# Message pass of a relational graph layer: the one-hot tiles made by VectorE, four at a time, with the node numbers in PSUM

## The diff under test

GpSimd's block is dropped. VectorE copies the node numbers into a PSUM bank once, and then, at the head of each iteration of its loop, makes the four one-hot tiles of a lot with one comparison of 128x512 elements, with both operands read as broadcasts. `over` is the helper that repeats each element of a column P times.

```diff
--- before.py
+++ after.py
@@ -2070,6 +2070,7 @@
         hot_made, scaled, mixed, product, added, fixed, turned, placed = k.begin(
             "hot_made", "scaled", "mixed", "product", "added", "fixed", "turned", "placed")
         filled, brow_made, chained, x_back = k.begin("filled", "biased", "dve", "x_loaded")
+        iota, (iota_laid,) = k.psum[BANK_V][:, 0:P], k.begin("carried")
         LAST = SCHUNKS - 1
         gate, brow = t["gate"], t["b_row"][:, 0:F]
         size = lambda b: min(Q, TILES - b * Q)
@@ -2085,17 +2086,6 @@
             return weight[g % 2][:, col:col + 1]
 
         with k.nc.Block() as block:
-            @block.gpsimd
-            def _(e):
-                e.wait_ge(*placed.at(1))
-                for i in range(LOTS):
-                    if i >= NH:
-                        e.wait_ge(*product.at(i - NH + 1))
-                    for n in range(Q):
-                        m = e.tensor_scalar(hot[i % NH][:, n * P:(n + 1) * P], c["node_iota"][:, :],
-                                            ed["local"][:, i * Q + n:i * Q + n + 1], None, ALU.is_equal)
-                    m.then_inc(*hot_made.up())
-
             @block.sync
             def _(e):
                 for b in range(FULL):
@@ -2186,11 +2176,19 @@
                 soft.mend_vector(e)
                 soft.mend_group_vector(e, 0, fixed)
                 e.wait_ge(*placed.at(1))
+                e.tensor_copy(iota, c["node_iota"][:, :]).then_inc(*iota_laid.up())
+                e.wait_ge(*iota_laid.at(1))
                 for i in range(LOTS + 1):
                     if i < LOTS:
                         g, where = group_of(i * Q)
                         if where == FIX and g + 1 < SGROUPS:
                             soft.mend_group_vector(e, g + 1, fixed)
+                        if i >= NH:
+                            e.wait_ge(*product.at(i - NH + 1))
+                        e.tensor_tensor(
+                            hot[i % NH][:, 0:Q * P].rearrange("p (t n) -> p t n", n=P),
+                            iota.unsqueeze(1).to_broadcast([P, Q, P]),
+                            over(ed["local"][:, i * Q:(i + 1) * Q], P), ALU.is_equal).then_inc(*hot_made.up())
                     if i < FULL:
                         if where == 0:
                             e.wait_ge(*placed.at(g + 1))
```

## What the kernel has to compute

```python
alpha = alpha / denom[seg]
msg = (xl_e.reshape(E, H, C) * alpha[..., None]).reshape(E, HC)
agg = jax.ops.segment_sum(msg, seg, num_segments=N * R).reshape(N, R, H, C)
h_rel = agg.mean(axis=2) + bias
gw = jax.nn.softmax(gate)
h_msg = jnp.einsum('r,nrc->nc', gw, h_rel)
```

## The kernel as it stood

| what | value |
|---|---|
| time, median of 3 runs | 8074.86 us (8072.14 to 8080.34) |
| the profiled execution | 8083.27 us, span 8081.4 us |
| VectorE (DVE) busy in the span | 4954.4 us, 61% |
| GpSimd (POOL) busy in the span | 5452.5 us, 67% |
| TensorE (PE) busy in the span | 4591.5 us, 57% |
| ScalarE (ACT) busy in the span | 1892.6 us, 23% |
| the one-hot comparisons on GpSimd (line 2095) | 832, from 6103.9 to 6867.3 us |

### Its profile

One profiled execution on the slowest core, in us unless ns is written; L12 is line 12 of the kernel. 1 busy time (PEld: TensorE's weight loads), 2 busy tenths in 40 slices (PEclk: granted clock), 3 DMA queues, 4 the chain that ended last, 5 costly groups with the idle time before them and its releaser, 6 DMA issues. The chain is left out here.

```text
span 8081.4 us, 86320 instructions
## 1 busy us (share of the span) xinstructions
PE 4591.5 (57%) x20103; PEld 3072.2 (38%) x20222; DVE 4954.4 (61%) x18680; ACT 1892.6 (23%) x4901; POOL 5452.5 (67%) x5731
## 2 busy tenths in 40 slices
PE   3343452444443444459788888878884566433343
PEld 3333332444433444434333333333334556333333
DVE  4333362444453444477688888888888998533334
ACT  0000031222222222231023323222235665400001
POOL 7777717777737777712277777777765777577775
PEclk6555565555565555579899999999998999655555
DMA  2111113333322333338899999999986887111111
GB/s 73 51 51 51 51 25 83 78 78 77 77 61 71 77 79 78 74 134 336 307 347 348 349 349 346 345 348 344 346 311 222 281 279 253 35 51 51 51 51 52
DMA packets 572435, 1348.04 MB, mean 167 GB/s; under 512 B 101141, under 2 KB 138997, under 8 KB 558761
## 3 DMA queue, kind: packets, MB, share of 16 engines
q0 software_dynamic: 228864, 628.13, 26.0%
q1 hardware_dynamic: 328604, 689.76, 24.1%
q10 hardware_dynamic: 14476, 24.62, 1.0%
HBM read 1003.21 MB, written 338.89 MB: 166 GB/s over the span
## 5 line engine op out<-in xcount | busy, mean ns | idle before, releaser
L942 POOL DMA_INDIRECT gat_ring<-gat_table,psrc_idx x1664 | 1643.5, 988 | 777.3 <-issue 498.2
L578 DVE TENSOR_TENSOR acc<-acc,bank 128x129 f32 (+1 forms) x1664 | 480.2, 289 | 1250.1 <-PE bank L541 1205.4
L1931 POOL DMA_INDIRECT pair<-right_table,idx_r_idx x782 | 788.5, 1008 | 365.8 <-issue 212.8
L510 POOL DMA_INDIRECT gcn_sum_ring<-gcn_table,src_idx x782 | 769.8, 984 | 275.2 <-issue 238.0
L1931 POOL DMA_INDIRECT acc<-left_table,idx_l_idx x782 | 789.9, 1010 | 238.7 <-issue 208.1
L510 POOL DMA_INDIRECT gin_sum_ring<-in_x,src_idx x782 | 781.2, 999 | 250.7 <-issue 237.1
L2006 ACT ACTIVATE positive<-positive 128x512 f32<-128x512 f32 x782 | 492.2, 630 | 1588.9 <-DVE positive L2036 1588.9
L1984 PE MATMUL bank<-pair,ident 128*128 128x512 f32 x1564 | 832.7, 615 | 1.3 <-issue 0.7
L1006 PE MATMUL bank<-gat_ring,gat_hot 128*128 128x130 f32 x3328 | 719.8, 392 | 118.1 <-DVE gat_hot L1126 116.1
L541 PE MATMUL bank<-gcn_sum_ring,gcn_sum_hot 128*128 x1664 | 417.8, 431 | 619.1 <-DMA gcn_sum_ring<-gcn_table,src_idx 586.4
L541 PE MATMUL bank<-gin_sum_ring,gin_sum_hot 128*128 x1664 | 405.2, 420 | 569.7 <-DMA gin_sum_ring<-in_x,src_idx 534.2
(11 more groups left out here) (521 smaller groups left out, 8770.9 us busy)
## 6 DMA issues: line engine op xcount, KB each, us to landing
kept<-acc SPq DMA_DIRECT2D x391, 512.0 KB, 6.1
x_rows<-kept SPq DMA_DIRECT2D x195, 1024.0 KB, 5.3
gat_place<-local_rows SPq DMA_DIRECT2D x128, 416.0 KB, 3.9
left_table<-rel_out SPq DMA_DIRECT2D x49, 1032.0 KB, 5.0
right_table<-rel_out SPq DMA_DIRECT2D x49, 1032.0 KB, 3.9
feat<-attr_rows SPq DMA_DIRECT2D x194, 256.0 KB, 7.9
gat_ring<-gat_table,psrc_idx POOLq DMA_INDIRECT x1664
types<-type_rows SPq DMA_DIRECT2D x98, 256.0 KB, 6.1
```

The source lines that it names most:

```text
L510: e.indirect_dma_start(ring[:, at:at + F], None, table[:, :], bass.IndirectOffsetOnAxis(ap=ed["src"][:, i:i + 1], axis=0)).then_inc(*got[b ...
L942: e.indirect_dma_start(ring[:, at:at + TROW], None, table[:, :], bass.IndirectOffsetOnAxis(ap=ed["psrc"][:, i:i + 1], axis=0)).then_inc(*g ...
L1931: e.indirect_dma_start(to[j % NG][:, n * LROW:(n + 1) * LROW], None, tab[:, :], bass.IndirectOffsetOnAxis(ap=idx[:, i:i + 1], axis=0)).the ...
```

## A guess before measuring

VectorE's queue was taken to set the message pass: 129 to 142 us more work, less 30 to 60 us coming back, left about +90 us. The forecast was 8162 us, with 8130 to 8190 us holding it 8 times in 10.

## Timing with the edit

The kernel now needs 0.52% more time.

The kernel got slower: 8112.98 us, median of 5 runs (8104.92 to 8124.15), against 8073.56 us (8070.57 to 8080.34, 5 runs) before. The ratio is 1.0052, 95% interval 1.0039 to 1.0064. The forecast was 8162 us, so the direction was right and the loss less than half of what was forecast.

What follows compares the result with a forecast made beforehand.

Steps and rivals of the forecast that it cites:

- VectorE sets the pass: Message pass: VectorE is the busiest engine, 183.80 of 200 us, 3.42 us of work in a 3.73 us period.
- A comparison costs 0.62 to 0.68 us of VectorE's time, 129 to 142 us in all: VectorE in the pass: 208 added 128x512 comparisons at 0.62 to 0.68 us a lot, 129 to 142 us more.
- The allowance of at most 60 ns for overlap: VectorE's back-to-back instructions in the pass: they overlap by some 60 ns at most, estimated from 3.42 us for twelve.
- PSUM does not change the price: VectorE's comparison: reading node numbers from PSUM costs the same, 678 ns with one PSUM operand against 685 ns from SBUF.
- Waits fill up, by 15 to 45 us: VectorE in the pass: comparisons fill the 26.8 us waiting for ScalarE and some of the 23.7 us for TensorE.
- the forecast of 30 to 60 us: VectorE in the pass: total coming back from filled waits and perhaps faster multiply-adds, leaving about +90 us.
- The multiply-adds give back at most 15 us: VectorE in the pass: multiply-adds may drop from median 342 to 333 ns once GpSimd is quiet, up to 15 us.
- the possibility that GpSimd really holds VectorE back: Rival in the pass: 1564 multiply-adds speed up by over 80 ns each, giving 8040 us; chance of faster 0.04.
- Nothing moves outside the pass: Stages outside the message pass: the prediction placed the change in the pass, about 6104 to 6871 us, with no outside term.

## Looking back

### Why the prediction was right in direction and wrong in size

The main cause of the slowdown is that VectorE, already busy 695 of the 768 us of the pass, took over the one-hot tiles: 117 us of work, found as the difference in VectorE's busy time between the changed kernel (787.71 us) and one that makes no tiles in the loop (670.48 us). The time rose by only 39.4 us (31.6 us between the two profiles) because three things came back: 25.0 us of VectorE's work that GpSimd's comparisons had caused, 35.1 us of VectorE's idle time that was filled, and 25.6 us in stages that were not edited, all read between the two profiles. 117.2 - 25.0 - 35.1 = 57.1 us, the growth of the pass (767.6 to 824.8 us); less 25.6 us it is the 31.6 us of the profiles, to rounding.

- *VectorE sets the pass.* Right. Its idle share in the pass fell from 9% to 4% (72.2 of 767.6 us, 37.1 of 824.8 us), while the DMA share fell from 0.78 to 0.73.
- *A comparison costs 0.62 to 0.68 us of VectorE's time, 129 to 142 us in all.* Over-sized by 12 to 25 us. The record of 683 ns was as forecast, but a lot pays 0.57 us, since each comparison overlaps with the instruction in front and the one behind. The allowance of at most 60 ns for overlap was too small; the figures it was estimated from (3.42 us for twelve instructions whose records add up to 3.88 us) give 39 ns an instruction.
- *PSUM does not change the price.* Right: with the node numbers read from SBUF a comparison took 684 ns and the ratio to before was 1.0050, against 1.0052.
- *Waits fill up, by 15 to 45 us.* This was the forecast of 30 to 60 us without its part for the multiply-adds, and right: 35.1 us. VectorE's wait for ScalarE went from 26.8 to 1.5 us, that for TensorE from 23.7 to 11.4 us.
- *The multiply-adds give back at most 15 us.* Under-sized. The forecast took the gap between their median, 342 ns, and their shortest, 333 ns, and set aside the possibility that GpSimd really holds VectorE back, because of their narrow spread. But the loss sat in some long records that a median hides: 220 of 1564 took over 400 ns, each started while a comparison of GpSimd was running, the longest took 483 ns and the mean was 359 to 360 ns. With GpSimd quiet the mean was 344 ns, none over 352 ns. So the holding back was real, though 16 ns a multiply-add and not the 80 ns that a faster kernel would have needed. With GpSimd's 832 comparisons put back beside VectorE's tiles, the mean was 361 ns again, the longest 496 ns, and the pass grew by 38.0 us. VectorE's busy time prices the effect at 25.0 us without the tiles on VectorE and 30.5 us with them.
- *Nothing moves outside the pass.* Never said, but the sum had no term for it, and this is the step that failed most: 25.6 us, more than any other error. It is beyond chance: nine profiles had 7308 to 7317 us outside the pass where GpSimd's program held comparisons, and 7281 to 7294 us where it held none. The stages ahead of the pass cannot feel what GpSimd does thousands of microseconds later; they changed because the program did. Twelve comparisons put back on GpSimd, with the rest of the change kept, brought 7311 us outside the pass where twelve one-column memsets (GpSimd writing zeros) left 7281 us; the time was 1.0079 of the time before with the comparisons and 1.0050 with the memsets. By what mechanism stays open.

With the terms inside the pass as measured, and none for the outside, the sum would have been 8074.86 us (the median that the forecast started from) + 57.2 us = 8132 us, just inside the forecast range of 8130 to 8190 us.

In the runs with GpSimd's 832 comparisons, which read SBUF, the multiply-adds, with two inputs in SBUF, had a mean of 359 to 362 ns; beside 832 one-column memsets, which only write, small as these are, it was 343 ns. The Trainium skill, on its page "SBUF — State Buffer", section "Who interferes with whom", states that a VectorE instruction with two SBUF inputs contends with a GpSimd instruction that reads SBUF, and not with one that only writes it. The runs agree.

How long one holds the other up is read from the records too. A comparison took 590 ns at the least, a multiply-add caught by one never more than 496 ns, against 343 to 347 ns alone, so it lost some 150 ns at most. All 220 multiply-adds over 400 ns before the change, and all 234 with both engines at work, ended before the comparison that they had started in. The same page of the Trainium skill states, in its section "SBUF: two separate sides", that of such two instructions the one that starts first gets the shared port pair for the whole instruction and the other fully blocks. The measurement differs: the multiply-adds were slowed for part of a comparison, not until its end.

### What to carry to other kernels

Before moving work between VectorE and GpSimd, read the mean and the longest of the records beside the median: here the price of sharing lay in one record of seven, and the difference of means times the count (16 ns times 1564, 25 us) was the term. Price a move on an engine's own timeline by the increase of its busy time in the stage (here 0.57 us where the record said 0.683 us), and take from it the idle time that the new work can fill. And when a change takes a kind of instruction out of an engine's program altogether, compare the untouched stages too before crediting or blaming the edited one.

### What was not expected of the hardware

In these nine profiles the duration of GpSimd's gathers went with whether its program held comparisons anywhere. With comparisons in it, even twelve, a gather of the first two layers took 952 ns in the median, without them 944 ns. In the third and fourth layers it was the other way round. The gathers of the first layer (gin_sum_ring) and the fourth (gcn_sum_ring), before and then after:

```profile
L510 POOL DMA_INDIRECT gin_sum_ring<-in_x,src_idx x782: 947/952/1821, 18.4 to 1045.5; - x196
L510 POOL DMA_INDIRECT gcn_sum_ring<-gcn_table,src_idx x782: 940/944/1442, 7010.4 to 8017.3; - x196
```

```profile
L510 POOL DMA_INDIRECT gin_sum_ring<-in_x,src_idx x782: 940/944/1520, 18.3 to 1037.7; - x196
L510 POOL DMA_INDIRECT gcn_sum_ring<-gcn_table,src_idx x782: 947/952/1471, 7036.5 to 8047.9; - x196
```

The gathers of the third layer (line 1931), before and after:

```profile
L1931 POOL DMA_INDIRECT pair<-right_table,idx_r_idx x782: 941/946/1986, 3966.7 to 6034.4; - x196
```

```profile
L1931 POOL DMA_INDIRECT pair<-right_table,idx_r_idx x782: 947/953/2195, 3930.0 to 6005.7; - x196
```

The 1664 gathers of the second layer, before and then after (busy us, mean ns, idle time before them):

```profile
L942 POOL DMA_INDIRECT gat_ring<-gat_table,psrc_idx x1664 | 1643.5, 988 | 777.3 <-issue 498.2 <-POOLq L819 270.9 <-PE bank L1006 8.2
```

```profile
L942 POOL DMA_INDIRECT gat_ring<-gat_table,psrc_idx x1664 | 1621.3, 974 | 775.4 <-issue 496.8 <-POOLq L819 268.9 <-PE bank L1006 9.8
```

They run closely one after another, and their 22 us less are most of the 27 us that this stretch lost. Why the kind of an instruction moves the time of others, and why the sign turns in later layers, stays open; shown is only that neither the number of instructions nor the amount of their work does it. Whether another kind of instruction than this comparison does the same was not tried.
